# One pass of gates and norms reordered, and the query norms' square roots taken together, in a fused two-layer transformer kernel

## The chip, the cores and the metric

The kernel runs on one core of a Trainium2 chip. The core has five engines, each with its own instruction stream: TensorE (PE in the profile, with its weight loads as PEld), VectorE (DVE), ScalarE (ACT), GpSimd (POOL) and SyncE (SP), which here issues nearly all the DMAs. The engines run at the same time and wait for each other only at counters (semaphores): an instruction raises one when it is done, another waits until the counter has reached a number. The metric is the device time of one execution in microseconds (us); less is better.

## The reference

The input x has 4096 tokens of 256 numbers. The program adds four blocks to it, one after the other:

```python
x = x + _L0_attn_ref(_layernorm(x), ...)   # a test-time memory: keys, queries and values from x, one gradient
                                           # step on two 256x256 layers, then both layers on the queries:
                                           #   for W, b in params: h = h + silu(h @ W + b)
x = x + _L0_ffn_ref(_layernorm(x), ...)    # 8 experts, softmax gate, weights under 0.1 dropped
x = x + _L1_attn_ref(_layernorm(x), ...)   # rotary attention, 16 heads of 16, 4096 x 4096 scores a head
x = x + _L1_ffn_ref(_layernorm(x), ...)    # x @ sign(weight).T
```

A softmax needs a shift so that no exponential overflows. This kernel uses a bound in place of the true maximum: the length of the query times the greatest length of a key. So it needs, for every query and head, the square root of a sum of 16 squares (4096 x 16 square roots), and for every head one greatest key length.

## The kernel before

The program has four stages one after the other: the memory's gradient and update; the expert stage; attention; the last layer with the store. Only the expert stage and its hand-over to attention are touched. The stage takes 1024 tokens in a pass (`NC // 2` = 4 passes, `it`), as two chunks of 512 (`j` = 0, 1). In one pass a chunk goes through: the two updated layers on the queries (h = h + silu(h W + b), twice); x1 = x + h; a layer norm; gates; experts; x2; another layer norm; key, query and value projections, rotation, the squares whose sums are the norms, and the splitting of keys and queries into three bf16 parts.

Nothing schedules the work: each engine's stream is written out by hand, and an engine does its instructions in the order in which they are written, waiting at each for its counters. The end of one pass and the start of the next are therefore joined like this:

- PE writes the first layer's products of both chunks of the next pass as soon as its own instructions allow (banks 0 to 3 of `ps`, counter `z1`), then waits for `h1` of each chunk to do the second layer (banks 4 to 7, counter `z2`). All of these are on L593, 8 matmuls a chunk and layer.
- ACT, at the end of a pass, copies the bf16 high parts (L920), loads the table of the square root, takes two chunks' square roots into `shq` (L1029), loads the table of the sigmoid, and does the sigmoids of the next pass (L987). ACT has one table at a time, and a function of another table needs a load (`ACT_TABLE_LOAD`), which the build puts ahead of the function. Copies and squares have none of their own in this stage.
- DVE, at the end of a pass, rotates (L1351 to L1356), adds the value bias (L1363), and in `norms` reduces the key norms to a maximum (L1369), copies the query norms out of PSUM into `nq` (L1371) and updates the running maximum `kmax` (L1373). Then the next pass: (z + b) * sigmoid (L1284), h + that (L1287 in layer 1, L1289 in layer 2), x1 (L1293), the layer norm.
- POOL splits keys and queries: three instructions for each of four tiles (L1095, L1097, L1099).

After the last pass ACT takes the root of `kmax` (L1031) and loads the table of Exp (L1035); DVE multiplies the roots in `shq` by the negative key bound, first 512 columns (L1390), then 3584 (L1391). SP stores the first 512 straight into the first query tile (L435), then all of `shq` to memory (L437), and then, in the same queue, the last pass's values and keys, and it loads the second half of keys and values for the first attention group (L395, L403). The functions that the change touches:

## Time and profile before

| | us |
|---|---|
| median of 3 runs (lowest to highest) | 2893.67 (2893.18 to 2896.02) |
| the profiled execution | 2895.98 |
| its span, first to last instruction | 2894.2 |
| busy: PE | 2664.7 (92%) |
| busy: ACT | 2051.5 (71%) |
| busy: DVE | 814.3 (28%) |
| busy: POOL | 180.2 (6%) |

Busy shares are averages over stages with different limits. In the profile's picture of the span in 40 slices ACT stands at 9 tenths or more from slice 14 to slice 38 (attention), while in the slices of the expert stage (5 to 13) it stands at 0 to 4, DVE at 5 to 7 and PE at 7 to 9. What a change in the expert stage is worth has to be read from that stage's own rows: at each step, which wait ends last.

### The profile page before, as it was taken

To read this page: it belongs to the slowest core of one execution; us is meant where nothing else is said; L and a number is where in the kernel's file an instruction comes from. 1 tells how busy PE (TensorE), PEld (TensorE's weight loads), DVE (VectorE), ACT (ScalarE), POOL (GpSimd) and SP (SyncE) were. 2 spreads that over 40 slices of the span, in tenths; PEclk is the share of its full clock that TensorE was granted. 3 is DMA by queue.
4 is the path that set the end of the run, shared out by engine and by line. 5 is a ranking of instruction groups with operands and counts; after the bars stand their busy time and mean duration, and the time that the engine had idled before them with its cause. 6 is when DMAs were issued, how large, how long until landed. Compare 5 with 4: busy or idle time off the path is not lost.

```text
span 2894.2 us, 60485 instructions
## 1 busy us (share of the span) xinstructions
PE 2664.7 (92%) x27180; PEld 1104.8 (38%) x27180; DVE 814.3 (28%) x1722; ACT 2051.5 (71%) x1545; POOL 180.2 (6%) x86
## 2 busy tenths in 40 slices
PE   6999787879797999999999999999999999999977
PEld 3555434333343333333333333333333333333336
DVE  4555667575755000100010001000100010001047
ACT  2222102020204999999999999999999999999951
POOL 2110103030303000000000000000000000000020
PEclk9999988888888999999999999999999999999989
DMA  3000103030306211211010102001211000000222
GB/s 119 30 29 30 44 8 117 15 124 8 109 8 125 54 20 22 45 33 18 12 28 18 33 19 49 11 11 20 44 23 33 18 18 14 11 11 17 96 78 73
DMA packets 101218, 115.17 MB, mean 40 GB/s; under 512 B 12553, under 2 KB 79379, under 8 KB 100883
## 3 DMA queue, kind: packets, MB, share of 16 engines
q1 hardware_dynamic: 99653, 110.21, 15.0%
q8 instruction: 214, 3.51, 0.5%
q10 hardware_dynamic: 1302, 1.05, 0.1%
q14 instruction: 49, 0.40, 0.0%
HBM read 68.78 MB, written 42.43 MB: 38 GB/s over the span
## 4 chain that ended last, share of the span: by engine, by line
PE 36%; ACT 26%; issue 25%; DVE 11%; DMA 0%; SPq 0%; DVEq 0%; ACTq 0%
ACT room L1042 24%; PE ps L806 9%; PE ps L813 7%; PE ps L593 7%; PE ps L737 6%; PE ps L666 2%; PE ps L574 2%; DVE room L1351 1%; PE ps L899 1%; ACT room L920 1%; PE ps L706 1%; DVE ln_stats L1129 1%; DVE room L1150 1%; DVE room L1404 1%; DVE room L1194 1%
## 5 line engine op out<-in xcount | busy, mean ns | idle before, releaser
L1042 ACT ACTIVATE room<-ps 128x1536 f32<-128x1536 f32 (+1 forms) x1280 | 1849.9, 1542 | 21.8 <-PE ps L806 21.8
L806 PE MATMUL ps<-room 99*32 99x512 bf16 x16384 | 1107.1, 380 | 48.8 <-DMA room<-shq 14.1
L813 PE MATMUL ps<-room 128*32 128x512 f32 x8192 | 1060.3, 593 | 9.5 <-DVE room L1404 8.4
L806 PEld LDWEIGHTS ps<-room 99*32 99x32 bf16 x16384 | 402.6, 95 | 1004.9 <-ACT room L1042 618.5
L1404 DVE COPY room<-ps 128x512 f32<-128x512 f32 x32 | 22.1, 691 | 1706.6 <-PE ps L813 1706.6
L920 ACT ACTIVATE room<-ps 128x1024 f32<-128x1024 f32 (+2 forms) x81 | 74.3, 932 | 563.5 <-PE ps L574 534.2
L593 PE MATMUL ps<-room 128*128 128x512 f32 x640 | 309.3, 641 | 37.1 <-DVE room L1287 17.4
L813 PEld LDWEIGHTS ps<-room 128*32 128x32 f32 x8192 | 245.0, 110 | 230.1 <-DVE room L1404 21.2
L737 PE MATMUL ps<-room 128*128 128x512 f32 x512 | 226.9, 600 | 8.0 <-DVE room L1336 8.0
L593 PEld LDWEIGHTS ps<-room 128*128 128x128 f32 x640 | 129.4, 207 | 201.3 <-issue 162.2
L574 PE MATMUL ps<-ident,room 128*128 128x128 f32 (+2 forms) x650 | 100.8, 307 | 89.7 <-DVE room L1150 48.1
L737 PEld LDWEIGHTS ps<-room 128*128 128x128 f32 x512 | 96.6, 192 | 136.5 <-issue 108.6
L1108 POOL TENSOR_TENSOR room<-room,bo 128x1024 f32<-128x1024 f32 x8 | 21.8, 2746 | 1887.6 <-issue 1871.2
L1336 DVE SCALAR_TENSOR_TENSOR room<-ps,room 128x256 f32<-128x256 f32 x256 | 109.9, 479 | 78.2 <-PE ps L737 77.1
L574 PEld LDWEIGHTS ps<-ident,room 128*128 128x128 f32 (+2 forms) x650 | 83.5, 158 | 125.5 <-DVE room L1150 55.0
L1409 DVE RECIPROCAL room<-room 128x512 f32<-128x512 f32 x32 | 107.3, 3353 | 1.1
L1095 POOL TENSOR_TENSOR room<-room 128x1024 f32<-128x1024 f32 x16 | 37.8, 2363 | 470.5 <-ACT room L920 470.5
L987 ACT ACTIVATE room<-ps,bcol 128x512 f32<-128x512 f32 x32 | 19.9, 685 | 58.3 <-PE ps L593 58.2
L666 PE MATMUL ps<-room 128*128 128x256 f32 x256 | 57.0, 381 | 1.0 <-ACT room L920 1.0
L1194 DVE SCALAR_TENSOR_TENSOR room<-ps,bcol,room 128x512 f32<-128x512 f32 x32 | 22.5, 745 | 109.6 <-ACT room L955 102.3
L1007 ACT ACTIVATE room<-ps,bcol 128x512 bf16<-128x512 f32 x32 | 20.2, 683 | 46.2 <-PE ps L593 46.2
L1082 POOL TENSOR_TENSOR room<-room 128x1024 f32<-128x1024 f32 x16 | 37.7, 2357 | 237.5 <-DVE room L1200 237.5
(126 smaller groups left out, 1053.9 us busy)
## 6 DMA issues: line engine op xcount, KB each, us to landing
room<-q_parts SPq DMA_DIRECT2D x192, 64.0 KB
room<-k_parts SPq DMA_DIRECT2D x24, 384.0 KB
room<-in_L_attn_x SPq DMA_DIRECT2D x16, 512.0 KB, 4.0
v_scratch<-room SPq DMA_DIRECT2D x8, 1024.0 KB, 5.0
room<-v_scratch SPq DMA_DIRECT2D x8, 1024.0 KB, 9.5
attn_scratch<-room SPq DMA_DIRECT2D x256, 32.0 KB, 1.7
room<-attn_scratch SPq DMA_DIRECT2D x16, 512.0 KB, 7.3
k_parts<-room SPq DMA_DIRECT2D x48, 128.0 KB, 3.7
```

Of the source, the lines that this page charges most:

```text
L574: return pe.transpose(dst, src, ident[0:k, 0:k])
L593: i = pe.matmul(ps[:, 2 * n + m, :], w[:, k, m * P:(m + 1) * P], x[:, k, :], start=(k == 0), stop=(k == KH - 1))
L666: i = pe.matmul(ps[:, bank, m * D:(m + 1) * D], left[:, s, m * P:(m + 1) * P], right[:, s, :], start=False, stop=False, skip_group_check=True)
L737: i = pe.matmul(ps[:, n % 4, :], c_xnT[j][:, k, s * P:(s + 1) * P], ew[:, k, 2 * p:2 * p + 2, :].rearrange("p e n -> p (e n)"), start=(k = ...
L806: mm = pe.matmul(ps[VW * c:VW * (c + 1), bank_of(n) + i, :], k_sb[par][0:QKROWS, h, keys], q_sb[j][0:QKROWS, h, :], start=True, stop=True)
L813: mm = pe.matmul(ps[VW * h:VW * (h + 1), ACC, :], v_sb[par][:, t, h * VW:(h + 1) * VW], prob[:, place(t * GH + h), :], start=(t == 0), sto ...
L920: return act.activation(dst, src, ACT.Copy)
L1042: act.activation(prob[:, ring:ring + SIZES[n], :], ps[:, bank:bank + SIZES[n], :], ACT.Exp, scale=DK ** -0.5).then_inc(exp_s, 1)
L1194: i = dve.scalar_tensor_tensor(zs[j][:, m, :], ps[:, banks[j] + m, :], col(b, m), s[j][:, m, :], ALU.add, ALU.mult)
L1336: dve.scalar_tensor_tensor(c_x[j][:, s, :], ps[:, (n + i) % 4, e * D:(e + 1) * D], wt[j][:, s, 2 * p + e:2 * p + e + 1], c_x[j][:, s, :], ...
L1404: dve.tensor_copy(o_sb, ps[:, ACC, :]).then_inc(o_s, 1)
L1409: dve.reciprocal(r_sb, r_sb).then_inc(r_s, 1)
```

## The change

The square roots in each pass are gone. DVE writes the query norms (now as bf16) straight into `shq`, and ACT takes the roots in place after the last pass, in two instructions of 512 and 3584 columns. A sigmoid table load is written out after the exponentials of a pass (a square-root table load in the last pass). And the first layer's sigmoid and DVE work of chunk 0 of the next pass stand ahead of the end of this pass: on ACT ahead of the last high-part copy, on DVE ahead of `norms(1)`.

```diff
--- before.py
+++ after.py
@@ -177,7 +177,6 @@
         red = [[take([ST, 1]) for _ in range(5)] for _ in range(2)]
         wT = two([CH], parts=E)
         lgT = wT
-        nq = two([CH], parts=H)
         used[0] = max(used[0], FIRST_GROUP)
         c_kr, c_qr, r1 = (two([KH, CH]) for _ in range(3))
         vst = two([ST, H * VW])
@@ -420,7 +419,6 @@
             load_query_parts(0, 0, 0)
             sp.dma_start(q_sb[0][SROW + 1:QKROWS], sh_d[1:3, 0:GH, 0:CH]).then_inc(q_in[0], 16)
             sp.wait_ge(C["nq"], NC)
-            sp.wait_ge(C["absq"], NC)
 
             def load_group(g, first):
 
@@ -978,14 +976,19 @@
                 def ready(name, j):
                     act.wait_ge(C[name], it * 2 + (j + 1))
 
-                for layer, b in ((1, "01"), (2, "02")):
-                    for j in range(2):
-                        ready(f"z{layer}", j)
-                        if layer == 2:
-                            ready("zs1", j)
-                        for m in range(KH):
-                            i = act.activation(c_s[j][:, m, :], ps[:, 4 * (layer - 1) + 2 * j + m, :], ACT.Sigmoid, bias=col(b, m))
-                        i.then_inc(C[f"s{layer}"], 1)
+                def gates(n, layer, j):
+
+                    act.wait_ge(C[f"z{layer}"], n * 2 + (j + 1))
+                    for m in range(KH):
+                        i = act.activation(c_s[j][:, m, :], ps[:, 4 * (layer - 1) + 2 * j + m, :], ACT.Sigmoid, bias=col(f"0{layer}", m))
+                    i.then_inc(C[f"s{layer}"], 1)
+
+                if it == 0:
+                    gates(0, 1, 0)
+                gates(it, 1, 1)
+                for j in range(2):
+                    ready("zs1", j)
+                    gates(it, 2, j)
                 for j in range(2):
                     act.wait_ge(C["xT"], it * 4 + (j + 1))
                     copy(c_xnT[j], pair(2 + j)).then_inc(C["xnT"], 1)
@@ -994,6 +997,7 @@
                 for j in range(2):
                     ready("lgm", j)
                     act.activation(ex[j], lg[j], ACT.Exp).then_inc(C["ex"], 1)
+                act.preload_act_table(ACT.Sigmoid if it < NC // 2 - 1 else ACT.Sqrt)
                 for j in range(2):
                     ready("wTp", j)
                     copy(wT[j], ps[0:E, 6 + j, :]).then_inc(C["wT"], 1)
@@ -1023,12 +1027,14 @@
                 first_part(0, 1)
                 squares(1)
                 first_part(1, 0)
+                if it < NC // 2 - 1:
+                    gates(it + 1, 1, 0)
                 first_part(1, 1)
-                for j in range(2):
-                    ready("nq", j)
-                    act.activation(shq[:, bass.ds(it * (2 * CH) + j * CH, CH)], nq[j], ACT.Sqrt).then_inc(C["absq"], 1)
             act.wait_ge(km_s, 1)
             act.activation(kmax[:, 1:2], kmax[:, 0:1], ACT.Sqrt).then_inc(km_q, 1)
+            act.wait_ge(C["nq"], NC)
+            act.activation(shq[:, 0:CH], shq[:, 0:CH], ACT.Sqrt).then_inc(C["absq"], 1)
+            act.activation(shq[:, CH:T], shq[:, CH:T], ACT.Sqrt).then_inc(C["absq"], 1)
 
 
             act.sem_inc(exp_s, AHEAD)
@@ -1277,16 +1283,27 @@
                     ready(name, j)
 
 
-                for layer, b in ((1, "01"), (2, "02")):
-                    for j in range(2):
-                        ready(f"s{layer}", j)
-                        for m in range(KH):
-                            i = dve.scalar_tensor_tensor(c_zs[j][:, m, :], ps[:, 4 * (layer - 1) + 2 * j + m, :], col(b, m), c_s[j][:, m, :], ALU.add, ALU.mult)
-                        chained(i, f"zs{layer}", j)
-                        if layer == 1:
-                            chained(dve.tensor_tensor(c_h[j], c_q[j], c_zs[j], ALU.add), "h1", j)
-                        else:
-                            dve.tensor_tensor(c_h[j], c_h[j], c_zs[j], ALU.add).then_inc(C["r"], 1)
+                def silu(n, layer, j):
+
+                    dve.wait_ge(C[f"s{layer}"], n * 2 + (j + 1))
+                    for m in range(KH):
+                        i = dve.scalar_tensor_tensor(c_zs[j][:, m, :], ps[:, 4 * (layer - 1) + 2 * j + m, :], col(f"0{layer}", m), c_s[j][:, m, :], ALU.add, ALU.mult)
+                    i.then_inc(C[f"zs{layer}"], 1)
+                    dve.wait_ge(C[f"zs{layer}"], n * 2 + (j + 1))
+
+                def first_layer(n, j):
+
+                    dve.wait_ge(cq_in[j], n * 16 + 16)
+                    silu(n, 1, j)
+                    dve.tensor_tensor(c_h[j], c_q[j], c_zs[j], ALU.add).then_inc(C["h1"], 1)
+
+                if it == 0:
+                    first_layer(0, 0)
+                first_layer(it, 1)
+                for j in range(2):
+                    silu(it, 2, j)
+                    ready("h1", j)
+                    dve.tensor_tensor(c_h[j], c_h[j], c_zs[j], ALU.add).then_inc(C["r"], 1)
                 for j in range(2):
                     ready("rT", j)
                     dve.wait_ge(cx_in[j], it * 48 + 48)
@@ -1368,7 +1385,7 @@
                     dve.wait_ge(C["np"], it * 4 + (2 * j + 1))
                     dve.tensor_reduce(kmax[:, 2 + j:3 + j], ps[0:H, 6, :], AX.X, ALU.max).then_inc(km_n, 1)
                     dve.wait_ge(C["np"], it * 4 + (2 * j + 2))
-                    dve.tensor_copy(nq[j], ps[0:H, 7, :]).then_inc(C["nq"], 1)
+                    dve.tensor_copy(shq[:, (it * 2 + j) * CH:(it * 2 + j + 1) * CH], ps[0:H, 7, :]).then_inc(C["nq"], 1)
                     dve.wait_ge(km_n, it * 4 + (2 * j + 1))
                     dve.tensor_tensor(kmax[:, 0:1], kmax[:, 0:1], kmax[:, 2 + j:3 + j], ALU.max).then_inc(km_n, 1)
                     dve.wait_ge(km_n, it * 4 + (2 * j + 2))
@@ -1380,14 +1397,17 @@
                 rope(1, 0, c_kr, "1kp")
                 rope(1, 1, c_qr, "1qp")
                 values(1)
+                if it < NC // 2 - 1:
+                    first_layer(it + 1, 0)
                 norms(1)
 
             dve.sem_inc(km_s, 1)
             dve.wait_ge(km_q, 1)
             dve.tensor_scalar(kmax[:, 2:3], kmax[:, 1:2], -SLACK, None, ALU.mult).then_inc(km_n, 1)
             dve.wait_ge(km_n, 2 * NC + 1)
-            dve.wait_ge(C["absq"], NC)
+            dve.wait_ge(C["absq"], 1)
             dve.tensor_scalar(shq[:, 0:CH], shq[:, 0:CH], kmax[:, 2:3], None, ALU.mult).then_inc(shift_s, 1)
+            dve.wait_ge(C["absq"], 2)
             dve.tensor_scalar(shq[:, CH:T], shq[:, CH:T], kmax[:, 2:3], None, ALU.mult).then_inc(shift_s, 1)
 
 
```

On ACT, the end of a pass and the start of the next. Before (L920 are the high-part copies, L1007 the squares, L1029 the roots, L987 the sigmoids of layer 1, waiting for `z1`):

```order
L920 ACTIVATE room<-room 128x1024 [waits c_rope,kv_out_1]
L920 ACTIVATE room<-room 128x1024 [waits c_rope,q_out_parts_1]
L1029 ACT_TABLE_LOAD
L1029 ACTIVATE shq<-room 16x512 [waits c_nq] x2
L987 ACT_TABLE_LOAD
L987 ACTIVATE room<-ps,bcol 128x512 [waits c_z1]
L987 ACTIVATE room<-ps,bcol 128x512
L987 ACTIVATE room<-ps,bcol 128x512 [waits c_z1]
L987 ACTIVATE room<-ps,bcol 128x512
L987 ACTIVATE room<-ps,bcol 128x512 [waits c_zs1,c_z2]
```

And with the change (the copies are on L918, the squares on L1011, the sigmoids on L983):

```order
L918 ACTIVATE room<-room 128x1024 [waits c_rope,kv_out_1]
L983 ACTIVATE room<-ps,bcol 128x512 [waits c_z1]
L983 ACTIVATE room<-ps,bcol 128x512
L918 ACTIVATE room<-room 128x1024 [waits c_rope,q_out_parts_1]
L983 ACTIVATE room<-ps,bcol 128x512 [waits c_z1]
L983 ACTIVATE room<-ps,bcol 128x512
L983 ACTIVATE room<-ps,bcol 128x512 [waits c_z2,c_zs1]
```

Two table loads and two square roots are gone between the copies and the sigmoids, and the first two sigmoids stand ahead of the second copy. The sigmoid table is loaded earlier in the pass, behind the gate's exponentials, where the square-root table follows in the last pass:

```order
L999 ACT_TABLE_LOAD
L999 ACTIVATE room<-room 128x32 [waits c_lgm] x2
L1000 ACT_TABLE_LOAD
L918 ACTIVATE room<-ps 8x512 [waits c_wTp] x2
L918 ACTIVATE room<-ps 128x1024 [waits c_xT]
```

Over the stage and the hand-over, ACT had 12 table loads and now has 9.

On DVE, at the same place. Before (L1363 the value bias, L1369 to L1373 `norms`, L1284 and L1287 the first layer of the next pass):

```order
L1363 TENSOR_TENSOR room<-ps,room 128x16x16 [waits kv_out_1,c_vp]
L1363 TENSOR_TENSOR room<-ps,room 128x16x16 x3
L1369 TENSOR_REDUCE kmax<-ps 16x1 [waits c_np]
L1371 COPY room<-ps 16x512 [waits c_np]
L1373 TENSOR_TENSOR kmax<-kmax 16x1 [waits kmax_neg]
L1284 SCALAR_TENSOR_TENSOR room<-ps,bcol,room 128x512 [waits c_s1,kmax_neg]
L1284 SCALAR_TENSOR_TENSOR room<-ps,bcol,room 128x512
L1287 TENSOR_TENSOR room<-room 128x1024 [waits c_zs1]
L1284 SCALAR_TENSOR_TENSOR room<-ps,bcol,room 128x512 [waits c_s1,c_h1]
L1284 SCALAR_TENSOR_TENSOR room<-ps,bcol,room 128x512
L1287 TENSOR_TENSOR room<-room 128x1024 [waits c_zs1]
```

And with the change (L1380 the value bias, L1386 to L1390 `norms`, L1290 and L1298 the first layer):

```order
L1380 TENSOR_TENSOR room<-ps,room 128x16x16 [waits kv_out_1,c_vp]
L1380 TENSOR_TENSOR room<-ps,room 128x16x16 x3
L1290 SCALAR_TENSOR_TENSOR room<-ps,bcol,room 128x512 [waits c_s1,c_queries_in_0]
L1290 SCALAR_TENSOR_TENSOR room<-ps,bcol,room 128x512
L1298 TENSOR_TENSOR room<-room 128x1024 [waits c_zs1]
L1386 TENSOR_REDUCE kmax<-ps 16x1 [waits c_np]
L1388 CAST shq<-ps 16x512 [waits c_np]
L1390 TENSOR_TENSOR kmax<-kmax 16x1 [waits kmax_neg]
L1290 SCALAR_TENSOR_TENSOR room<-ps,bcol,room 128x512 [waits c_s1,c_queries_in_1,kmax_neg]
L1290 SCALAR_TENSOR_TENSOR room<-ps,bcol,room 128x512
L1298 TENSOR_TENSOR room<-room 128x1024 [waits c_zs1]
```

The three instructions of chunk 0's first layer now stand ahead of the three of `norms(1)`; those of chunk 1 stay behind them.

On ACT after the last pass, before (L1031 the root of `kmax`, L1042 the exponentials of attention):

```order
L920 ACTIVATE room<-room 128x1024 [waits c_rope,kv_out_1]
L920 ACTIVATE room<-room 128x1024 [waits c_rope,q_out_parts_1]
L1029 ACT_TABLE_LOAD
L1029 ACTIVATE shq<-room 16x512 [waits c_nq] x2
L1031 ACTIVATE kmax<-kmax 16x1 [waits kmax]
L1035 ACT_TABLE_LOAD
L1042 ACTIVATE room<-ps 128x2048 [waits pv,scores]
```

And with the change:

```order
L918 ACTIVATE room<-room 128x1024 [waits c_rope,kv_out_1]
L918 ACTIVATE room<-room 128x1024 [waits c_rope,q_out_parts_1]
L1034 ACTIVATE kmax<-kmax 16x1 [waits kmax]
L1036 ACTIVATE shq<-shq 16x512 [waits c_nq]
L1037 ACTIVATE shq<-shq 16x3584
L1041 ACT_TABLE_LOAD
L1048 ACTIVATE room<-ps 128x2048 [waits pv,scores]
```

The roots of all queries now stand between the root of `kmax` and the table of Exp, and DVE's second multiplication of `shq` waits for the second of them.

## Rows read from the trace of the kernel before

**Rows 1.** Windows: length, busy (x count) of PE PEld DVE ACT POOL, clock, DMA, GB/s.

```profile
484.00:487.50 3.50, 0.00 (x0) 0.00 (x0) 1.39 (x2) 3.15 (x5) 3.42 (x2) 0.99 1.00 368
488.00:494.00 6.00, 4.80 (x6) 2.17 (x7) 4.14 (x4) 0.00 (x0) 5.89 (x3) 0.50 1.00 351
```

**Rows 2.** Timeline of ACT there: start us, us, engine, line, operation, count, idle before.

```profile
479.91 1.06 ACT L920 ACTIVATE room<-room 128x1024 bf16<-128x1024 f32 x1 [5.15 <-DVE room L1356]
...
482.28 1.15 ACT L1029 ACTIVATE shq<-room 16x512 bf16<-16x512 f32 x2
483.45 1.28 ACT L987 ACT_TABLE_LOAD   x1
484.74 2.42 ACT L987 ACTIVATE room<-ps,bcol 128x512 f32<-128x512 f32 x4
...
498.86 1.26 ACT L987 ACTIVATE room<-ps,bcol 128x512 f32<-128x512 f32 x2 [2.17 <-PE ps L593]
```

**Rows 3.** Timeline of DVE, same stretch.

```profile
468.65 0.14 DVE L1373 TENSOR_TENSOR kmax<-kmax 16x1 f32<-16x1 f32 x1
...
479.74 1.41 DVE L1363 TENSOR_TENSOR room<-ps,room 128x256 f32<-128x256 f32 x4
...
482.26 1.63 DVE L1373 TENSOR_TENSOR kmax<-kmax 16x1 f32<-16x1 f32 x1
486.11 1.41 DVE L1284 SCALAR_TENSOR_TENSOR room<-ps,bcol,room 128x512 f32<-128x512 f32 x2 [2.21 <-ACT room L987]
487.55 1.59 DVE L1287 TENSOR_TENSOR room<-room 128x1024 f32<-128x1024 f32 x1
...
498.23 1.22 DVE L1289 TENSOR_TENSOR room<-room 128x1024 f32<-128x1024 f32 x1
...
502.74 1.22 DVE L1293 TENSOR_TENSOR room<-room,ps 128x1024 f32<-128x1024 f32 x1
```

**Rows 4.** Timeline of PE, same stretch.

```profile
476.55 7.10 PE L593 MATMUL ps<-room 128*128 128x512 f32 x16 [0.53 <-DVE room L1351]
489.20 9.62 PE L593 MATMUL ps<-room 128*128 128x512 f32 x16 [5.55 <-DVE room L1287]
```

**Rows 5.** Timeline of POOL, same stretch.

```profile
481.77 2.12 POOL L1095 TENSOR_TENSOR room<-room 128x1024 f32<-128x1024 f32 x1
483.96 1.89 POOL L1097 TENSOR_TENSOR room<-room,ones 128x1024 bf16<-128x1024 f32 x1
485.94 2.13 POOL L1099 TENSOR_TENSOR room<-room 128x1024 bf16<-128x1024 f32 x1
488.02 3.11 POOL L1095 TENSOR_TENSOR room<-room 128x1024 f32<-128x1024 f32 x1
```

**Rows 6.** Timeline of all engines at the hand-over to attention.

```profile
913.68 1.89 POOL L1097 TENSOR_TENSOR room<-room,ones 128x1024 bf16<-128x1024 f32 x1
913.70 0.20 ACT L1031 ACTIVATE kmax<-kmax 16x1 f32<-16x1 f32 x1 [0.55 <-DVEq L1385]
...
914.11 1.60 DVE L1390 TENSOR_SCALAR shq<-shq,kmax 16x512 bf16<-16x512 bf16 x1
915.64 3.07 DVE L1391 TENSOR_SCALAR shq<-shq,kmax 16x3584 bf16<-16x3584 bf16 x1
915.65 2.12 POOL L1099 TENSOR_TENSOR room<-room 128x1024 bf16<-128x1024 f32 x1
...
918.74 0.35 SPq L437 DMA_DIRECT2D shift_rows<-shq  x1
```

**Rows 7.** Timeline of ACT, the first exponentials.

```profile
921.77 3.22 ACT L1042 ACTIVATE room<-ps 128x2048 f32<-128x2048 f32 x2 [6.57 <-PE ps L806]
```

**Rows 8.** Timeline of SP, the load of the late values.

```profile
937.33 0.43 SPq L403 DMA_DIRECT2D room<-v_scratch  x1
```

**Rows 9.** DMA issues, 905 to 960 us: count, KB each, median us to landing.

```profile
room<-v_scratch SPq DMA_DIRECT2D x1, 1024.0 KB, 12.0
```

**Rows 10.** Timeline of PE in the first attention block.

```profile
951.33 1.04 PE L806 MATMUL ps<-room 99*32 99x512 bf16 x16
```


## The prediction

> **What bounds the kernel now.** I read the slices of the span first, to see that the expert stage (some 340 to 912 us) is no stage of one busy engine, then the chain of waits around the end of a pass, then the timelines of the engines there. Three passes end with a next one behind them, and their rows repeat to within 0.2 us; the first of the three stands for all.
>
> The reader should follow one chain. ACT finishes its last copy at 480.97 (479.91 + 1.06), loads a table, takes two roots (482.28 to 483.43), loads the next table (483.45, 1.28) and starts the next pass's sigmoids at 484.74 [rows 2]. DVE then has (z + b) * sigmoid of chunk 0 at 486.11 and h1 at 487.55, to 489.14 [rows 3]. PE had finished the first layer's products at 483.65 (476.55 + 7.10) and waited 5.55 us for that h1, to 489.20 [rows 4]. So the boundary hangs on ACT and DVE while PE stands. The wait costs a second time: the granted clock was 0.99 until 487.5 and 0.50 from 488 to 494, that is 1.2 GHz in place of 2.4 [rows 1], and the 16 second-layer matmuls took 9.62 us where 16 of the same form took 7.10 [rows 4]. ACT's sigmoids of chunk 1 followed at 498.86, and x1 at 502.74 [rows 2, 3].
>
> **POOL in the way of DVE.** This decides how much comes back. While POOL splits keys and queries, a DVE instruction with two operands in SBUF stands until the POOL instruction under way ends. kmax on 16x1 takes 0.14 us at 468.65, but 1.63 at 482.26, to 483.89, just when POOL's instruction of 481.77 ends (2.12 later, 483.89) [rows 3, 5]. h1 took 1.59 from 487.55 while the same addition without POOL takes 1.22 (498.23): POOL's third instruction ended at 488.07, h1 at 489.14, 1.07 later, and POOL's next, due at 488.02, took 3.11 in place of 2.12 [rows 3, 5]. So the two alternate, instruction by instruction. (z + b) * sigmoid, which reads PSUM, took 1.41 at 486.11 with POOL busy and is not held [rows 3].
>
> The Trainium skill, page SBUF — State Buffer, section "SBUF: two separate sides", has the rule behind these rows: the port pair shared by VectorE and GpSimd is an exclusive lock, held for a whole instruction, and the loser is fully blocked; it counts VectorE instructions with two SBUF inputs among those that need it. It speaks against this change, since h1 is moved to a time at which POOL is busy. By that rule, and by the rows, the boundary gives 4.3 us as worked out below; without it, 6.9.
>
> **The change part by part, first boundary.** Times are those of the profiled execution; what lies ahead of 476.55 stays.
>
> - Sigmoids of chunk 0. No table load or root is left in front; the sigmoid table is loaded early in the pass, where ACT's next instruction waits for the experts on PE, which hides it; without that cover it would cost 1.28 a pass. They wait only for PE: half of 7.10 after 476.55 is 480.10 [rows 4], and two sigmoids take 1.26 [rows 2]: 481.4. Before they ended at about 486.0.
> - What is queued behind that wait on ACT: the last copy, at 479.91 before, now 481.4 to 482.5. Its reader is POOL's fourth instruction, which starts only at 488.02 [rows 5], so nothing waits. Chunk 1's sigmoids follow at 483.7, when PE is done, to 485.0.
> - h1 of chunk 0. DVE ends the value bias at 481.15 (479.74 + 1.41), does 1.41 from 481.5 to 482.9, and asks for h1 at 482.95. POOL holds until 483.89; h1 takes 1.07: 484.96 [rows 3, 5]. PE starts the second layer at 485.02 instead of 489.20, after an idle of 1.4 instead of 5.55 us. I take the clock as kept, since it stood at 0.99 through the first 3.5 us after PE's stop [rows 1]; 8 matmuls: 488.57.
> - norms(1), now behind h1: reduce and copy 1.1 (from the end of the value bias, 481.15, to 482.26) [rows 3]: 486.1; then kmax is held until POOL's second instruction, begun at 484.96, ends (1.89): 486.85, so 486.95.
> - h1 of chunk 1 is queued behind the norms: 1.41 to 488.4; POOL's third (2.13) holds until 489.05; 1.07: 490.12. PE's other 8 matmuls: 490.2 to 493.75, after an idle of 1.6 us.
> - What is late next. Chunk 1's layer-2 sigmoids 493.8 to 495.05 (1.26), 1.41 on DVE to 496.5, then the last addition, held by POOL's sixth instruction. POOL gave way to h1 of chunk 1 and to the addition of chunk 0: its fourth runs 490.12 to 492.24, the addition to 493.3, the fifth to 495.2, the sixth to 497.35. The addition ends at 498.4, and x1 starts there, 4.3 us earlier than 502.74. From there POOL is done and the pass goes on as before.
>
> Three boundaries: 13.0 us. Bounds of one: if POOL held nothing, the same steps give 482.95 + 1.22 for h1, 488.2 for chunk 1's, 491.8 for PE and 495.8 for x1, a gain of 6.9. If the clock fell to 1.2 GHz for the whole second layer, 16 matmuls take twice 7.10: 485.02 + 14.2 = 499.2, x1 at about 503.2 and a loss of 0.5. I take 4.3, nearest to the rows.
>
> **The hand-over to attention.** The root table is loaded early, so the root of kmax is at 913.70 as before, its 0.20 is followed by the first 512 roots, 0.58 (half of 1.15) [rows 2, 6], and DVE can ask for its first multiplication at 914.6 instead of 914.11. That cost nothing before 915.57 anyway: the instruction took 1.60, to 915.71, because POOL held until 913.68 + 1.89 = 915.57 [rows 6]. Cost 0. The 3584 roots are not in the trace: 7 times 0.575 is 4.0, 3.5 times the copy's 1.06 per 1024 is 3.7 [rows 2]; I take 3.7, to 918.2. The Exp load behind it (1.28, as the other loads) ends at 919.5, ahead of the first exponential at 921.77 [rows 7], so that is covered. But DVE's second multiplication came through at 917.77, when POOL's instruction of 915.65 ended, and took 0.94 to 918.71 [rows 6]; now it asks at 918.25, when POOL has already begun the next, of 2.12 [rows 5], to 919.9, and ends at 920.8. SP stores the rows at 920.9 instead of 918.74 [rows 6], and everything queued behind on SP is 2.1 later, to the load of the late values: issued at 939.4 in place of 937.33 [rows 8], landing 12.0 later [rows 9] at 951.4 to 951.9, while the first scores on late keys started at 951.33 [rows 10]. That is a wait of 0 to 0.6; bounds 0 and 2.1, I take 0.3.
>
> Sum: -13.0 + 0.3 = -12.7. The profiled execution took 2895.98 us (span 2894.2, 1.8 around it), so 2883.3; the median of the runs shown is 2.3 lower, which gives 2881.0.
>
> **Rivals.**
> - POOL's hold doesn't decide, because DVE gets through between POOL's instructions or the hold falls beside other waits: 6.9 a boundary, 2893.7 - 20.7 + 0.3 = 2873.3. For: 1.59 for h1 is a mild hold. Against: kmax at 482.26 stood to the very end of POOL's instruction. Chance 0.10.
> - PE's clock is the bound: it falls in the gaps of 1.4 and 1.6 us with 3.55 us of matmuls between, and 14.2 us for the second layer give the 5.55 us back. For: it fell in this boundary before. Against: it held 0.99 for 3.5 us of idle [rows 1]. Three times +0.5, and 0.3: 2895.5. A partial fall (9.62 instead of 7.10, as in rows 4) only gives 3.5 a boundary, 2883.5, and belongs to the forecast. Chance 0.08.
> - Slower: POOL does not give way. Its six instructions follow each other with 0.07 us between, 12.2 us from 481.77, to some 494.3 with the gaps. If h1 of chunk 0, now asked for in their middle, got its turn only behind all of them, it would end at 495.4, PE stand 11.8 us and run its 16 matmuls in 9.62, and x1 start at 509.3: +6.6 a boundary, 2893.7 + 19.8 = 2913.5. It decides as soon as h1 is passed over three times (483.89, 485.85, 488.0). Against: h1 at 487.55 came in directly between POOL's third and fourth [rows 3, 5]. Chance 0.03.
> - The change doesn't do what it says: a function between the preload and the sigmoids needs another table, and the load comes back in front of them. Two loads of 1.28 would return to ACT, and the sigmoids of chunk 0 come at 482.9 instead of 480.1; h1 then falls behind POOL's second instruction and x1 is some 2 us later: 2.3 a boundary, 2887. Against: the order shows none there. Chance 0.03.
>
> **How the numbers follow.** Forecast 0.76, with its own range of 2877 to 2886 (plus or minus 1.3 us a boundary for who gets the port first, and 0 to 2.1 at the hand-over). The range of 2875 to 2888 takes in the last rival and the upper edge of the first, and leaves out the rest of the first, the second and the third, together under 0.2. A difference of under 0.2% (5.8 us) can't be told from none: faster is the forecast but for 0.02 of its slow end, the first and the last rival, 0.87; within 0.2% that slow end and the second, 0.10; slower the third, 0.03.
>
> **What would show it.** Right: in the profile after, PE's second layer starts 1 to 2 us after its first ends, with the clock at 2.4 GHz; h1 of chunk 0 ends at the end of a POOL instruction plus 1.07; x1 comes about 4.3 us earlier per boundary; 9 table loads; L1037 takes 3.3 to 4.0 us and the store of the shift rows comes some 2 us later against the first exponential. Wrong: a PE wait for h1 of 4 us or more, 0.50 through the second layer, or a stop of PE for DMA in the middle of the first attention block.

## The result and the profile after

| | before | after |
|---|---|---|
| median (4 runs each) | 2893.91 | 2874.32 |
| lowest to highest | 2893.18 to 2896.02 | 2869.60 to 2876.54 |
| the profiled execution, span | 2895.98, 2894.2 | 2873.54, 2871.7 |

The ratio is 0.9929, with a 95% interval of 0.9912 to 0.9946. The change makes the kernel faster by 19.6 us, where 12.7 were forecast; 2874.3 lies just below the range of 2875 to 2888. The prediction was wrong in size: the three boundaries gave 14.4 us where it had worked out 13.0, and a part of the pass that it took as unchanged became shorter as well.

**The boundary.** All rows of after in this part stand at the first boundary. The first layer starts there 1.90 us earlier than before (474.65 against 476.55 in [rows 4]), so 1.90 has to be taken off a time of the prediction before it is compared. PE first (start, us, engine, line, operation, count, idle before):

```profile
474.65 7.11 PE L591 MATMUL ps<-room 128*128 128x512 f32 x16 [0.53 <-DVE room L1368]
483.14 3.70 PE L591 MATMUL ps<-room 128*128 128x512 f32 x8 [1.39 <-DVE room L1298]
488.18 3.70 PE L591 MATMUL ps<-room 128*128 128x512 f32 x8 [1.34 <-DVE room L1298]
```

The wait of 5.55 us in [rows 4] has become two of 1.39 and 1.34, and the second layer's two groups take 3.70 each in place of one stretch of 9.62. ACT, in the same stretch:

```profile
478.36 1.26 ACT L983 ACTIVATE room<-ps,bcol 128x512 f32<-128x512 f32 x2 [5.49 <-PE ps L591]
479.51 1.05 ACT L918 ACTIVATE room<-room 128x1024 bf16<-128x1024 f32 x1
481.79 1.26 ACT L983 ACTIVATE room<-ps,bcol 128x512 f32<-128x512 f32 x2 [1.22 <-PE ps L591]
```

No root and no table load is left between the sigmoids, and ACT waits for PE. Now DVE, and behind it POOL, whose instructions decide when DVE's two-operand additions end:

```profile
481.17 1.92 DVE L1298 TENSOR_TENSOR room<-room 128x1024 f32<-128x1024 f32 x1
...
484.21 0.64 DVE L1390 TENSOR_TENSOR kmax<-kmax 16x1 f32<-16x1 f32 x1
484.88 1.41 DVE L1290 SCALAR_TENSOR_TENSOR room<-ps,bcol,room 128x512 f32<-128x512 f32 x2
486.32 1.80 DVE L1298 TENSOR_TENSOR room<-room 128x1024 f32<-128x1024 f32 x1
...
496.15 1.21 DVE L1310 TENSOR_TENSOR room<-room,ps 128x1024 f32<-128x1024 f32 x1
```

```profile
479.88 2.12 POOL L1101 TENSOR_TENSOR room<-room 128x1024 f32<-128x1024 f32 x1
482.08 2.75 POOL L1103 TENSOR_TENSOR room<-room,ones 128x1024 bf16<-128x1024 f32 x1
484.91 2.13 POOL L1105 TENSOR_TENSOR room<-room 128x1024 bf16<-128x1024 f32 x1
487.00 3.11 POOL L1101 TENSOR_TENSOR room<-room 128x1024 f32<-128x1024 f32 x1
...
493.02 2.12 POOL L1105 TENSOR_TENSOR room<-room 128x1024 bf16<-128x1024 f32 x1
```

h1 of chunk 0 is asked for at 481.17, POOL's instruction ends at 482.00, and h1 ends at 483.09, 1.09 later; for chunk 1 POOL ends at 487.04 and h1 at 488.12, 1.08 later. kmax stands until POOL's second instruction ends at 484.83, and POOL's own two instructions next to an h1 are stretched to 2.75 and 3.11. x1 starts 21.50 us after the first layer instead of 26.19.

**The rest of the pass.** The next table has the lengths of the sections of each pass, from rows of both traces. "Norm to experts" runs from the start of x1 of chunk 0 to the start of x2 of the same chunk (the addition behind the experts), and holds the layer norm, the gate and the experts of chunk 0. "Projections" runs from x2 of chunk 1 to PE's first layer of the next pass, "boundary" from there to x1. The experts of chunk 1 in between took 32.4 to 32.5 in every pass of both.

| us | pass 0 | 1 | 2 | 3 | after less before |
|---|---|---|---|---|---|
| start of x1 in pass 0, before | 361.11 | | | | |
| start of x1 in pass 0, after | 361.80 | | | | +0.7 |
| norm to experts, before | 52.56 | 54.01 | 54.06 | 54.08 | |
| norm to experts, after | 50.94 | 52.25 | 52.21 | 52.19 | -7.1 |
| projections, before | 30.50 | 30.50 | 30.51 | | |
| projections, after | 29.45 | 30.50 | 30.49 | | -1.1 |
| boundary, before | 26.19 | 26.34 | 26.37 | | |
| boundary, after | 21.50 | 21.49 | 21.50 | | -14.4 |
| first scores of attention, before | | | | 919.83 | |
| first scores of attention, after | | | | 898.03 | -21.8 |

The boundaries are the forecast's 13.0 and 1.4 more; nearly all of the rest is in sections that it took over as they were. What differs there is PE's clock. These are the windows of "norm to experts" in pass 1 (length, busy time and count of PE, PEld, DVE, ACT, POOL, granted clock, DMA share, GB/s), first before, then after:

```profile
502.74:556.75 54.01, 44.12 (x117) 19.56 (x117) 31.22 (x111) 5.55 (x8) 0.00 (x0) 0.81 0.09 26
```

```profile
496.15:548.40 52.25, 43.06 (x117) 19.15 (x118) 31.22 (x112) 6.83 (x9) 0.00 (x0) 0.84 0.15 44
```

PE's 117 instruction records and DVE's 31.2 us are the same; ACT has 1.28 more, the sigmoid load that the change puts there. Only the clock's mean moved, from 0.81 to 0.84. It stands at one of two levels, 1.2 or 2.4 GHz, so the question is where it is low. Before, from 2 us behind the start of x1:

```profile
504.70:524.70 20.00, 12.30 (x29) 4.88 (x30) 11.71 (x55) 3.29 (x5) 0.00 (x0) 0.50 0.15 51
525.00:540.00 15.00, 14.35 (x37) 6.19 (x36) 9.39 (x35) 1.38 (x3) 0.00 (x0) 1.00 0.00 0
```

And after:

```profile
495.80:509.00 13.20, 6.53 (x20) 3.50 (x20) 12.09 (x52) 1.02 (x1) 0.00 (x0) 0.50 0.59 179
...
513.00:515.50 2.50, 2.50 (x4) 0.27 (x2) 0.00 (x0) 0.00 (x0) 0.00 (x0) 0.50 0.00 0
516.00:540.00 24.00, 23.35 (x58) 10.19 (x58) 14.07 (x45) 3.61 (x5) 0.00 (x0) 1.00 0.00 0
```

In both, PE waits for DVE's layer norm in this section (5.96 us ahead of the second group of transposes before, 5.08 after), and the clock is low around that wait. But before it is low for at least 20 us without a break, and after for at least 13.2 and again for 2.5. What that costs stands in PE's rows: the first gate product (x4 of 128x512), the transposes with the small turns of the first gate (x12), the second gate product and the first products of the experts. Before, and then after:

```profile
513.01 3.58 PE L706 MATMUL ps<-room 128*8 128x512 f32 x4 [1.11 <-ACT room L920]
517.36 2.46 PE L574 MATMUL ps<-ident,room 128*128 128x128 f32 x12 [0.77 <-ACT room L920]
520.41 3.58 PE L706 MATMUL ps<-room 128*8 128x512 f32 x4 [0.59 <-ACT room L920]
523.92 2.48 PE L737 MATMUL ps<-room 128*128 128x512 f32 x4
```

```profile
506.41 3.23 PE L704 MATMUL ps<-room 128*8 128x512 f32 x4 [1.11 <-ACT room L918]
510.41 1.41 PE L572 MATMUL ps<-ident,room 128*128 128x128 f32 x12 [0.77 <-DVE room L1156]
512.59 3.56 PE L704 MATMUL ps<-room 128*8 128x512 f32 x4 [0.77 <-ACT room L918]
516.07 1.98 PE L735 MATMUL ps<-room 128*128 128x512 f32 x4
```

The same four groups took 12.10 us before and 10.18 after, 1.92 less, and the section is 1.76 shorter. The Trainium skill, page TensorE: Matmul & The Clock Gate, section "HAM oscillation — how this bites in real kernels", describes a kernel whose repeated waits for DMA bring the clock down again and again, so that each stretch behind a wait starts at half rate; the trace agrees with that here, for PE's waits for DVE: the 8 transposes behind the wait of 5.96 us took 1.97 us, where 8 of the same form took 1.09 at 502.88, and the low stretch comes back in passes 2 and 3 (0.50 from 648 to 668 in pass 2).

**The hand-over to attention**, all engines but PE, after:

```profile
892.45 3.17 ACT L1037 ACTIVATE shq<-shq 16x3584 bf16<-16x3584 bf16 x1
...
893.77 2.12 POOL L1105 TENSOR_TENSOR room<-room 128x1024 bf16<-128x1024 f32 x1
...
895.64 1.28 ACT L1041 ACT_TABLE_LOAD   x1
895.66 1.17 DVE L1411 TENSOR_SCALAR shq<-shq,kmax 16x3584 bf16<-16x3584 bf16 x1 [1.82 <-ACT shq L1037]
...
896.86 0.35 SPq L435 DMA_DIRECT2D shift_rows<-shq  x1
```

The 3584 roots took 3.17 us, not 3.7 (nor the 3.3 to 4.0 named as a sign of being right), and so ended 0.3 us before POOL's instruction; DVE's multiplication went through when that ended, as before. The store of the shift rows stands 6.75 us behind the start of the last kmax update (890.11), exactly as before (911.99 to 918.74).

### The profile page after: what moved, and what is told of

It is laid out like the page before. It is cut to its first block, busy times and chain, and to the rows that moved or that the text cites. A ratio compares the mean times of both kernels' runs of the same rounds, so it can differ in the third digit from the quotient of the medians.

```text
span 2871.7 us, 60480 instructions
## 1 busy us (share of the span) xinstructions
PE 2652.1 (92%) x27180; PEld 1100.8 (38%) x27180; DVE 811.9 (28%) x1722; ACT 2046.7 (71%) x1536; POOL 182.7 (6%) x86
## 3 DMA queue, kind: packets, MB, share of 16 engines
q10 hardware_dynamic: 1302, 1.05, 0.1%
## 4 chain that ended last, share of the span: by engine, by line
PE 36%; ACT 26%; issue 26%; DVE 12%; DMA 0%; SPq 0%; DVEq 0%; ACTq 0%
ACT room L1048 24%; PE ps L804 9%; PE ps L811 7%; PE ps L591 7%; PE ps L735 6%; PE ps L664 2%; PE ps L572 2%; DVE room L1368 1%; PE ps L897 1%; DVE room L1156 1%; DVE ln_stats L1135 1%; DVE room L1424 1%; DVE room L1200 1%; ACT room L918 1%; PE ps L704 1%
## 5 line engine op out<-in xcount | busy, mean ns | idle before, releaser
L918 ACT ACTIVATE room<-ps 128x1024 f32<-128x1024 f32 (+2 forms) x81 | 74.3, 932 | 556.3 <-PE ps L572 529.7
L591 PE MATMUL ps<-room 128*128 128x512 f32 x640 | 300.2, 624 | 28.6 <-DVE room L1298 9.0
L735 PE MATMUL ps<-room 128*128 128x512 f32 x512 | 226.5, 600 | 6.6 <-DVE room L1353 6.6
L591 PEld LDWEIGHTS ps<-room 128*128 128x128 f32 x640 | 125.7, 201 | 187.6 <-issue 154.4
L735 PEld LDWEIGHTS ps<-room 128*128 128x128 f32 x512 | 96.3, 191 | 134.1 <-issue 108.0
L1114 POOL TENSOR_TENSOR room<-room,bo 128x1024 f32<-128x1024 f32 x8 | 21.8, 2744 | 1887.2 <-issue 1871.0
L572 PEld LDWEIGHTS ps<-ident,room 128*128 128x128 f32 (+2 forms) x650 | 85.0, 159 | 123.1 <-DVE room L1156 52.4
L983 ACT ACTIVATE room<-ps,bcol 128x512 f32<-128x512 f32 x32 | 20.2, 683 | 70.5 <-PE ps L591 70.5
L1200 DVE SCALAR_TENSOR_TENSOR room<-ps,bcol,room 128x512 f32<-128x512 f32 x32 | 22.5, 744 | 108.6 <-ACT room L953 101.3
L664 PEld LDWEIGHTS ps<-room 128*128 128x128 f32 x256 | 48.3, 190 | 10.0 <-ACT room L918 1.9
```

The source lines that it names most:

```text
L572: return pe.transpose(dst, src, ident[0:k, 0:k])
L591: i = pe.matmul(ps[:, 2 * n + m, :], w[:, k, m * P:(m + 1) * P], x[:, k, :], start=(k == 0), stop=(k == KH - 1))
L664: i = pe.matmul(ps[:, bank, m * D:(m + 1) * D], left[:, s, m * P:(m + 1) * P], right[:, s, :], start=False, stop=False, skip_group_check=True)
L735: i = pe.matmul(ps[:, n % 4, :], c_xnT[j][:, k, s * P:(s + 1) * P], ew[:, k, 2 * p:2 * p + 2, :].rearrange("p e n -> p (e n)"), start=(k = ...
L918: return act.activation(dst, src, ACT.Copy)
L1200: i = dve.scalar_tensor_tensor(zs[j][:, m, :], ps[:, banks[j] + m, :], col(b, m), s[j][:, m, :], ALU.add, ALU.mult)
```

## The experiments

Two theories were to be told apart for the 7 us more. By the first, the boundary is right as worked out, and the rest is PE's clock in sections that the change doesn't touch. By the second, the change itself saves more than worked out, through one of its parts. A further question was which part makes the boundary shorter. Each run was timed beside the kernel before on the same chip (medians of before in the groups: 2894.5, 2893.2, 2893.7); this is what they gave, with the sections of the profiled execution in the order of the passes:

| run | median us | ratio to before, 95% | norm to experts | projections | boundary |
|---|---|---|---|---|---|
| a_again | 2876.01 | 0.9924 to 0.9950 | 50.9, 52.3, 52.2, 54.5 | 29.4, 30.5, 30.5 | 21.5, 21.5, 21.5 |
| b_again | 2893.47 | 0.9976 to 1.0005 | 50.9, 54.0, 54.1, 54.1 | 29.4, 30.5, 30.5 | 26.1, 26.3, 26.4 |
| a_nohoist | 2883.63 | 0.9948 to 0.9974 | 52.4, 53.7, 53.8, 53.8 | 30.5, 30.5, 30.5 | 23.3, 23.3, 23.3 |
| b_hoist | 2888.11 | 0.9972 to 0.9989 | 50.9, 50.9, 53.7, 54.1 | 29.5, 27.8, 30.5 | 23.4, 25.1, 26.0 |
| a_warm | 2889.31 | 0.9973 to 0.9991 | 56.6, 55.4, 55.4, 55.4 | 30.1, 30.3, 30.5 | 21.5, 21.5, 21.5 |
| a_warm2 | 2870.01 | 0.9903 to 0.9956 | 50.6, 52.1, 52.1, 52.1 | 29.5, 30.5, 30.5 | 21.5, 21.5, 21.5 |
| b_warm2 | 2882.00 | 0.9956 to 0.9997 | 50.6, 50.6, 50.6, 50.6 | 30.2, 30.5, 30.5 | 25.8, 26.2, 26.3 |
| a_warm3 | 2860.72 | 0.9872 to 0.9926 | 50.6, 50.6, 50.6, 52.3 | 27.8, 27.8, 27.8 | 21.5, 21.5, 21.5 |
| b_warm3 | 2872.16 | 0.9908 to 0.9935 | 52.2, 50.6, 50.6, 50.6 | 27.8, 27.8, 27.8 | 25.9, 25.8, 25.8 |
| a_nopool | 2870.97 | 0.9907 to 0.9960 | 52.4, 53.9, 54.1, 54.1 | 30.5, 30.5, 30.5 | 19.4, 19.4, 19.5 |
| a_late | 2871.99 | 0.9912 to 0.9939 | 52.5, 53.9, 54.1, 54.1 | 30.5, 30.5, 30.5 | 19.4, 19.4, 19.4 |
| a_best | 2856.16 | 0.9857 to 0.9887 | 50.6, 50.6, 50.6, 50.6 | 27.8, 27.8, 27.8 | 19.4, 19.4, 19.4 |

**a_again and b_again: the two kernels once more, unaltered.**

> The changed kernel once more, unaltered, for a second trace and more times. In the first trace the stretch from x1 of chunk 0 to x2 of chunk 0 (the gate section) was 50.94, 52.25, 52.21 and 52.19 us in the four passes, against 52.56, 54.01, 54.06 and 54.08 before. Theory A (the 1.8 us a pass that the prediction did not have come from where TensorE's clock rises and falls, and that place is fixed by what the program does): the four values come again to within 0.2, and the median is 2874 plus or minus 2. Rival B (the place is drawn anew in every execution): values of a single pass differ by 1 to 2 us between the two traces, and the times spread over several us as they did (2869.6 to 2876.5).

> The kernel before, unaltered, for a second trace. Among its runs beside the last kernels were four of 17 at 2873 to 2876 us with a granted clock of 0.971 instead of 0.965 to 0.967. Theory A (same program, same stretches: what differs between its executions is where TensorE's clock rises and falls): boundary 26.2 to 26.4 again; if the traced execution is one of the 2894 us, gate sections near 54; if it is one of the 2874 us, gate sections and projections at the short values (50.6 to 52.3 and 27.8 to 29.5) and the boundaries shorter by up to the 2.5 us that its second layer loses to the low clock. Rival (the 20 us are in attention): the expert stage as in the first trace, attention shorter.

After came out at 2876.0 in a second group of runs. Three passes of "norm to experts" repeat to 0.01 us, as theory A had it, and one is 54.5 where the first trace had 52.2, as the rival had it: so neither theory holds alone. Before, in its second trace, has a pass 0 of 50.94 and projections of 29.44, the lengths of after's pass 0 and not those of its own first trace. So the 2 us that after gained up to the end of pass 0 (+0.69, -1.62, -1.05) can't be put down to the edit: the kernel before has either length. The boundaries, in contrast, repeat to 0.06 us in both. Of the 43 timed executions of before on the chip of b_again, 37 lie between 2891 and 2896, but six stand apart: 2875.38 and 2881.37 among the 11 of b_again, and four from 2872.92 to 2875.52 in the group of a_warm2. None of the six was profiled, so all that is known of them is a higher mean clock: 0.971 in five and 0.969 in the one at 2881.37, against 0.965 to 0.967.

**a_nohoist: roots together and early loads, in the order of before.** The two calls ahead of the end of the pass go back to the start of the next:

```diff
-                if it == 0:
-                    gates(0, 1, 0)
+                gates(it, 1, 0)
...
-                if it == 0:
-                    first_layer(0, 0)
+                first_layer(it, 0)
```

> The changed kernel with the first layer of the next pass back behind norms(1), on ACT and on DVE; the roots at the end and the early table loads stay. By the steps of the prediction: sigmoids of chunk 0 at 481.0 (behind the last copy), h1 of chunk 0 asked for at 485.4 and ended at 486.9 (behind kmax, held by POOL), h1 of chunk 1 at 490.1, as with the hoist, because norms stand ahead of chunk 0's work instead of chunk 1's. So theory (the loads and roots that left ACT give nearly all of the boundary, the hoist under 1 us): boundary (first layer on PE to x1) 21.5 to 22.5, time 2874 to 2878. Rival (the hoist gives the boundary): boundary 24 or more, time over 2882.

Missed: the boundary is 23.27, not 21.5 to 22.5, and the median 2883.6, not 2874 to 2878. PE, and the two rows of DVE that hold it up:

```profile
476.04 7.11 PE L591 MATMUL ps<-room 128*128 128x512 f32 x16 [0.53 <-DVE room L1364]
486.50 8.83 PE L591 MATMUL ps<-room 128*128 128x512 f32 x16 [3.35 <-DVE room L1295]
```

```profile
481.76 1.64 DVE L1386 TENSOR_TENSOR kmax<-kmax 16x1 f32<-16x1 f32 x1
...
484.88 1.56 DVE L1295 TENSOR_TENSOR room<-room 128x1024 f32<-128x1024 f32 x1
```

With ACT's loads and roots gone, the norms on DVE, whose kmax waits for POOL, are late next. PE stands for 3.35 us and its second layer takes 8.83, where 16 of the same form took 7.11 above it, so part of it ran at the lower clock (0.54 from 486.5 to 490). The median lies where the rival had it (over 2882), the boundary short of the rival's 24. Of the boundary's 4.7 to 4.9 us the loads and roots bring 2.9 to 3.1, and the hoist the other 1.8; I had put the hoist's share below 1.

**b_hoist: the hoist alone, with the roots of each pass left where they were.** On ACT and DVE the two calls stand as in the change, and the sigmoid table is loaded early as there; each pass still takes its two roots, which need their own table, so that the sigmoid table is loaded once more behind them.

> The other part alone: the first layer of chunk 0 hoisted as in the change, with the sigmoid table loaded early, but two roots in every pass as before, so a root table load, two roots and a sigmoid table load stand on ACT between the last copy and chunk 1's sigmoids. Theory: the second root waits for the query norms of chunk 1 at about 486.2, then 0.6 and a load of 1.28: chunk 1's sigmoids at 488.2, h1 at 492.1, some 2 us later than with the change, boundary 23.5, time 2880. Rival (the hoist is all that matters): boundary 21.5, time 2874.

The boundaries are 23.4, 25.1 and 26.0; only the first is what was expected (23.5), and the median is 8 us above the expected 2880. At the first one, ACT and then PE:

```profile
480.90 1.28 ACT L1038 ACT_TABLE_LOAD   x1
...
484.63 0.63 ACT L1038 ACTIVATE shq<-room 16x512 bf16<-16x512 f32 x1 [1.80 <-DVE room L1391]
485.27 1.28 ACT L985 ACT_TABLE_LOAD   x1
486.57 2.42 ACT L985 ACTIVATE room<-ps,bcol 128x512 f32<-128x512 f32 x4
```

```profile
490.69 3.70 PE L593 MATMUL ps<-room 128*128 128x512 f32 x8 [3.53 <-DVE room L1301]
```

The hoisted sigmoids are early, but the second root now waits for DVE's norms, which stand behind h1, and the sigmoids of chunk 1 queue behind root and load. At the second and third boundary the clock fell as well: the 8 matmuls behind that wait of 3.53 us took 5.40 and 6.34 there instead of 3.70. Beside the same group of before, the roots and loads alone bring 10.9 us, the hoist alone 6.4 and both together 18.5: within the scatter of these runs (2882.9 to 2896.0 for b_hoist) the two add, and no run shows that one needs the other.

One pass of b_hoist also shows which low clock costs. In pass 1 its "norm to experts" starts at 498.37 and takes 50.94, and the clock is low only in its first part:

```profile
500.00:513.00 13.00, 5.55 (x13) 1.98 (x13) 11.48 (x53) 1.61 (x2) 0.00 (x0) 0.50 0.41 127
513.00:549.31 36.31, 34.21 (x97) 15.50 (x97) 18.15 (x56) 5.22 (x7) 0.00 (x0) 1.00 0.00 0
```

As the runs below show, the section needs 50.6 when the clock is never low. So the low clock through the first gate product, a stretch in which PE waits 5.74 us for DVE's layer norm, cost only 0.3. The further 1.3 of after and 3.1 of before go with the low clock behind that product: the second gate product took 1.88 here but 3.56 and 3.58 there, and the transposes ahead of it 1.41 here and in after but 2.46 in before.

**a_warm and a_warm2: after, with idle matmuls where PE waits in "norm to experts".** They write into a bank that is free there and nothing reads them:

```diff
+                def idle_work(bank, n):
+
+                    for _ in range(n):
+                        pe.matmul(ps[:, bank, :], w0["1"][:, 0, 0:P], ew[:, 0, 0:2, :].rearrange("p e n -> p (e n)"), start=True, stop=True)
...
+                    idle_work(*((5, 6), (7, 10))[j])
...
+                idle_work(7, 2)
...
+                idle_work(7, 4)
```

The first call stands behind the transposes of the two chunks of h (6 and 10), the others ahead of the first gate product (2) and behind it (4); a_warm2 has 3, 5, 1 and 2.

> The changed kernel with 22 matmuls a pass on PE whose results nobody reads (6 and 10 behind the two transposes of the retrieved rows, 2 and 4 around the first gate product), put where PE waits for DVE or ACT. Theory A (clock): the granted clock stays at 1.00 through the gate section, transposes take 1.1 instead of 1.97 and gate products 1.9 instead of 3.2 to 3.6, and the section falls below 52.2, to 48 to 51 us a pass: 2861 to 2872. Rival (the section is held by DVE's layer norm, not by PE's clock): the clock stays at 1.00 and the section stays at 52.2, time 2874.

> The changed kernel with half as many idle matmuls as a_warm (3 and 5 behind the transposes, 1 and 2 around the first gate product, 0.89 us each), so that they fit into PE's waits. Theory A (the gate section's length is TensorE's clock): clock 1.00 from one first layer to the next gate, section 50.4 to 51.0 in all four passes, in place of 50.9 to 54.5; boundary 21.5 as before; time some 5 us under the changed kernel: 2869 to 2872. Rival (DVE's layer norms set the section): 52.2, time 2875.

a_warm missed by its size: each of these matmuls is two records of 0.45 us, 0.89 together. The clock stood at 1.00 all through the section, but PE came late to its own transposes (20 records of idle work, 8.75 us, ahead of the second group), and the section took 55.4. With half as many (a_warm2) the median was as expected, but the section had the expected length (50.6) only in pass 0 and took 52.1 in the others, near the rival's 52.2. The clock still fell there just ahead of the second gate product: its 4 records took 3.39 us, against 1.88 for the first. That rival, a bound by DVE's layer norm, is ruled out by the next runs.

**b_warm2: the same idle work in the kernel before.**

> The same idle matmuls in the kernel before. Theory A: the section is 50.4 to 51.0 there too, so that the two kernels differ by the boundaries alone: 2894 minus 3.3 x 4 = 2881, and the gap to a_warm2 falls from 19 to 13 to 15 us (three boundaries of 4.7 to 4.9). Rival (the change shortens the gate section by something other than the clock, as an ACT table load or the order on DVE): the section stays 1.8 longer than in a_warm2, the gap stays at 19.

"Norm to experts" takes 50.6 in every pass, instead of 52.6 in pass 0 and 54 in the others, and the mean clock of the section is 1.00 instead of 0.81 (pass 1). So 3.4 to 3.5 us of passes 1 to 3 of the kernel before are PE's clock in this one section, with nothing altered but the idle work, and the section needs 50.6 when the clock is kept. The gap to a_warm2 is 12.0, under the expected 13 to 15, as a_warm2 keeps 52.1 in three passes.

**a_warm3 and b_warm3: the clock kept in the projections too.** Both have the idle work of the runs before and two further idle matmuls a pass, which multiply by the identity: one where PE waits at the end of the experts of chunk 1, one just ahead of the first key projection, whose wait for its input is moved behind it. This pair compares the kernels with the clock kept in both in these two sections.

```diff
+                    if j == 1:
+                        pe.matmul(ps[:, 6, :], ident[:], c_xnT[1][:, 0, :], start=True, stop=True)
...
+                pe.matmul(ps[:, 0, :], ident[:], c_xnT[1][:, 0, :], start=True, stop=True)
```

> a_warm2 with two more idle matmuls a pass around the transposes ahead of the key projection, where the clock falls too (16 matmuls took 9.45 us in the kernel before, 7.13 at the higher level). Theory A: the projection takes 7.1 and the stretch from x2 of chunk 1 to the first layer falls from 30.5 to about 28: 2.5 a pass, so 8 to 10 under a_warm2: 2859 to 2863. Rival: the two matmuls cost as much as they bring: 2869 to 2872.

> The idle matmuls of a_warm3 in the kernel before: the clock is then kept in the gate section and ahead of the projection in both, and they differ by the change alone. Theory A: gate 50.6, x2 of chunk 1 to first layer 27.8, boundary 26.2 to 26.4; time over a_warm3 by three boundaries of 4.7 to 4.9, that is 2874 to 2876 against 2860.7. Rival (the change gives more than its boundaries): over 2878.

The window of "norm to experts" in pass 1, in b_warm3 and then in a_warm3:

```profile
498.84:549.42 50.58, 45.61 (x135) 20.35 (x134) 31.22 (x112) 5.55 (x8) 0.00 (x0) 1.00 0.08 24
```

```profile
493.34:543.93 50.59, 45.38 (x133) 20.27 (x134) 31.24 (x112) 6.83 (x9) 0.00 (x0) 1.00 0.14 43
```

The section is now the same with and without the change, and so are the projections (27.76). What stays of the change is 2872.16 - 2860.72 = 11.4 us. In the traces it is 4.40, 4.29 and 4.25 at the boundaries, 12.9 together, and the two profiled executions lie 13.0 apart; one slow "norm to experts" fell in each trace, pass 3 of the one and pass 0 of the other. (b_warm3 was expected at 2874 to 2876 and came out at 2872.2, and its boundaries at 25.8 to 25.9 instead of 26.2 to 26.4.) At the boundary of b_warm3 the clock still falls, as in before: the second layer took 9.32 us. That loss is a part of what the change takes away.

**a_nopool: after, with POOL's splitting of the queries cut to one column a chunk.** The other columns of the split parts stay at zero.

```diff
-                        pool.tensor_tensor(r1[j], src[j], parts[j][0], ALU.subtract).then_inc(C["r1"], 1)
+                        w = CH if i == 0 else 1
+                        pool.tensor_tensor(r1[j][:, :, 0:w], src[j][:, :, 0:w], parts[j][0][:, :, 0:w], ALU.subtract).then_inc(C["r1"], 1)
```

> The changed kernel with POOL's splitting of the queries cut to one column of each half (the second and third parts of the queries are zero but for that column), so that POOL holds nothing at the boundary once the keys are split. Theory (POOL's hold costs what the prediction worked out between its two cases, 4.3 with it and 6.9 without): boundary 21.5 minus 1.5 to 2.6 = 18.9 to 20.0 and first additions h1 of 1.22 in place of 1.92 and 1.80. Rival (the hold falls beside other waits): boundary 21.5.

DVE's h1 of chunk 0 and the kmax update, at the first boundary:

```profile
482.79 1.23 DVE L1303 TENSOR_TENSOR room<-room 128x1024 f32<-128x1024 f32 x1
...
485.13 0.14 DVE L1395 TENSOR_TENSOR kmax<-kmax 16x1 f32<-16x1 f32 x1
```

1.92 has become 1.23, 0.64 has become 0.14, and a boundary takes 19.44, 2.06 less, both as expected. But "norm to experts" went back to 54 in this kernel, with a clock of 0.81 in pass 1:

```profile
495.71:549.63 53.92, 44.01 (x117) 19.54 (x118) 31.23 (x112) 6.83 (x9) 0.00 (x0) 0.81 0.17 52
```

Of 6.2 us at the boundaries, the three sections behind them give back 5.5 (1.67, 1.84 and 1.94). What a shorter wait gave in one place, the clock took back in another.

**a_late: after, with the splitting of the queries put off to the next pass's experts.** POOL waits until the experts' weights of the next pass are there; all work is done.

```diff
+                        if i == 1 and it < NC // 2 - 1:
+                            pool.wait_ge(C["w"], (it + 1) * 2 + 2)
```

> The changed kernel, in which POOL, but for the last pass, starts on the queries only when the next pass's expert weights are done (counter w), so that its instructions fall beside the experts, where DVE reads PSUM. Nothing is left out. Theory (POOL's hold costs 2.06 a boundary, as a_nopool's 19.44 against 21.50): boundary 19.4, experts unchanged at 32.4; gate section by the clock 50.9 to 54.1; time 2864 to 2872. Rival (POOL now holds DVE in the experts): x2 of chunk 0 to chunk 1 over 33.

POOL's first query instruction of the first boundary now stands nearly 29 us behind x1 (495.78), in the experts:

```profile
524.44 2.12 POOL L1103 TENSOR_TENSOR room<-room 128x1024 f32<-128x1024 f32 x1 [42.84 <-issue]
```

The boundary is 19.44, as without the work, and the experts of chunk 1 take 32.4 as ever, since their DVE work reads PSUM. Again the section "norm to experts" took most of it back, and the median of 2872.0 stands at the upper end of the 2864 to 2872 expected.

**a_best: a_late with the idle matmuls of a_warm3** (3 instead of 2 behind the first gate product).

> a_late with the idle matmuls of a_warm3, three behind the first gate product in place of two. Both causes together: boundary 19.4, gate 50.6, x2 of chunk 1 to first layer 27.8 in every pass: 2860.7 - 3 x 2.06 = 2854, 2852 to 2857. If the shorter boundary lets the clock fall in the gate section as it did in a_nopool (54 a pass): 2858 to 2866.

All sections are at their shortest in every pass: 50.6, 27.8 and 19.4. The median is 2856.16, 37.5 us below before and some 18 below after (medians of different groups). It beats both kernels.

## Why the prediction was wrong in size

- **The chain on ACT, DVE and PE** held. Less the earlier start, h1 of chunk 0 ended at 483.09 where 483.06 was worked out, PE's second layer began at 483.14 (worked out 483.12), and h1 of chunk 1 ended at 488.12 (488.22). The waits of 1.39 and 1.34 were 1.4 and 1.6 in the forecast, and the clock was kept through them (0.99 from 482 to 495.7). x1 came at 496.15, 0.35 earlier than worked out: POOL's sixth instruction ended at 495.14 instead of 495.45.
- **POOL's hold** held, and its rival's price too. POOL and DVE alternate, each h1 ends 1.08 to 1.09 behind the POOL instruction that was under way, and the boundary without POOL is 19.44: 6.75 to 6.92 less than before, where the rival had 6.9. The measured median of 2874.3 lies only 1.0 from the 2873.3 of that rival (POOL's hold doesn't decide), but by chance: the hold did decide, and the missing time was found elsewhere. The rule on the Trainium skill's page SBUF — State Buffer, section "SBUF: two separate sides", which was weighed there, agrees with both: with POOL at work 21.5, without it 19.44.
- **Three boundaries, 13.0.** Measured 14.4 in the two traces: 0.35 at each boundary for x1, and the second and third boundary of before are 26.34 and 26.37, not the 26.19 that stood for all. With the clock kept around them in both kernels (a_warm3, b_warm3) it is 12.9.
- **The hand-over, +0.3.** Measured 0. The roots were 3.17 us instead of 3.7, so DVE did not miss its turn. By the working, the side of POOL's instruction on which the roots end decides 2.1 us on SP, and the estimate was 0.5 us too long to tell.
- **"From there POOL is done and the pass goes on as before."** This is the step that failed: a term of 0 that measured -7.1 in "norm to experts" and -1.1 in the projections. Of these, pass 0 (2.0 with its later start) is chance between two executions, since no changed boundary stands ahead of it and b_again has the same lengths. The 1.8 to 1.9 a pass of passes 1 to 3, 5.5 together, are PE's clock: DVE's busy time there is the same, the same PE groups took 1.92 less in pass 1, the mean clock rose from 0.81 to 0.84, and with the clock kept by idle work the section is 50.6 in both kernels. Nor is it a saving that any part of the change makes by itself: a_nopool and a_late hold the whole change and a_nohoist a part of it, with boundaries of 19.4 and 23.3 instead of 21.5, and they take 53.7 to 54.1 again. That the clock was low for less time behind a boundary of 21.5, in five passes of six, is luck as far as these runs show. The row that could have warned was in the trace of before: its own pass 0 took 52.56 for the same work that took 54.0 in the others, so the section's length was not fixed.

The sum with that term is -14.4 - 5.5 - 2.0 = -21.9 of the 22.5 us between the two spans. The first scores of attention come 21.8 earlier; the rest lies behind them and was not followed up. The medians lie 19.6 apart, since before's profiled execution was 2.1 above its median and after's 0.8 below. Without pass 0 the terms give 14.4 + 5.5 = 19.9, beside these 19.6.

**What stays open.** Which stretch of "norm to experts" loses the clock depends on the program and sometimes on the execution: 52.2 in five of six passes of after behind a boundary and 54.5 in one, 54 in a_nopool and a_late, which arrive there earlier still. In the traces without idle work pass 0 took 50.9 where x1 started at 361.8 or later and 52.4 to 52.6 where it started by 361.1, so a difference of under a us in the start goes with it. Whether the start itself decides, and what about the arrival does, is not shown. Nor is it shown in which sections the executions of before at 2873 to 2875 us gained their 20 us.
